# Attention stage: output projection of the first three batches interleaved with the last pair; softmax sums kept per batch; pair output copied between two exponentials

## The edit

The stage of the output projection is gone; its work is done inside the attention's block. The projection's `ps_r` and `ps_y` lie in `ps_s`, which is free once the last pair's maxima are taken. In the last pair TensorE does one piece (of four matmuls) of spreading or projecting among the scores of each step; six of the eight chunks (three batches) start so, and the last two follow the last pair. `SS` holds the sums as 128x128 for each batch, in place of 128x512 for all, with one reciprocal for each batch. The last pair's transfers are issued by two engines, those of the other pairs by one as before, with the sums first. The copy of a pair's output comes after the third of the four exponentials of the next pair's second step, not after the fourth.

```diff
@@ helper
+        def send(engine, i, h):
+            b, hp = pair_of(i)
+            u = i % 2
+            for half in range(2):
+                g, head = 32 * (2 * h + half), 2 * hp + h
+                at = b * N + half * CW
+                row = head * DH + half * CT
+                engine.dma_start(SS[row:row + CT, b, :], oT[g + DH:g + DH + 1, u, :]).then_inc(s_oc[u], 16)
+                engine.dma_start(OT[head * DH:(head + 1) * DH, at:at + CW], oT[g:g + DH, u, :]).then_inc(s_oc[u], 16)
...
@@ vector, behind the maxima
+            def scaled(c): ...   # on = ps_r * OT, waits s_r, s_y
+            def add(c): ...      # X += ps_y, waits s_y
+            def measured(c): ... # statistics of X, waits s_x
+            for u in range(2):
+                dve.wait_ge(s_oc[u], 128 * (B - 1) * HP // 2)
+            for b in range(B - 1):
+                nc.vector.reciprocal(SS[:, b, :], SS[:, b, :]).then_inc(s_rs, 1)
+            scaled(0)
+            for c in range(EARLY):
+                if c + 1 < EARLY:
+                    scaled(c + 1)
+                add(c)
+                measured(c)
+            for u in range(2):
+                dve.wait_ge(s_oc[u], 128 * PAIRS // 2)
+            nc.vector.reciprocal(SS[:, B - 1, :], SS[:, B - 1, :]).then_inc(s_rs, 1)
+            scaled(EARLY)
+            scaled(EARLY + 1)
+            add(EARLY)
+            measured(EARLY)
+            add(EARLY + 1)
+            measured(EARLY + 1)
...
@@ scalar
                     for n in range(4):
                         ...
-                    if s == 1 and i:
-                        evac_out(i - 1)
+                        if s == 1 and n == 2 and i:
+                            evac_out(i - 1)
             evac_out(PAIRS - 1)
+            act.wait_ge(s_oe, PAIRS)
+            send(act, PAIRS - 1, 1)
...
@@ tensor
+            def spread(c, j): ...   # ps_r[:, u, j] <- sel, SS[:, b]; waits s_rs, s_on
+            def project(c, j): ...  # ps_y[:, c % 2, j] <- on, wo; waits s_on, s_x
+            def piece(s, n):
+                if s == 0:
+                    spread(0, n)
+                elif s % 2:
+                    spread((s + 1) // 2, n)
+                else:
+                    project(s // 2 - 1, n)
...
                         by_key(i, s, n)
                         if j < PAIRS:
                             by_query(j, t, n // 2, n % 2)
+                        elif i == PAIRS - 1:
+                            piece(s, n)
                         if n == 1 and PT_ * i + s >= 2:
                             values((PT_ * i + s - 2) // PT_, (s - 2) % PT_)
             values(PAIRS - 1, PT_ - 2)
             values(PAIRS - 1, PT_ - 1)
+            whole(project, 3)
+            whole(spread, 5)
+            whole(project, 4)
+            whole(project, 5)
+            whole(spread, EARLY)
+            whole(spread, EARLY + 1)
+            whole(project, EARLY)
+            whole(project, EARLY + 1)
-def stage_project(nc, sems, W, K, A):
...
```

More of the change, by code:

```diff
@@ L1184, in stage_attention @@
     identb = K["identb"]
-    QT, KT, vx, OT, SS = A["QT"], A["KT"], A["vx"], A["OT"], A["SS"]
+    X, QT, KT, vx, OT, SS = K["X"], A["QT"], A["KT"], A["vx"], A["OT"], A["SS"]
     st = ExitStack()
@@ L1194, in stage_attention @@
         r1 = m.sb("r1", [P, 256])
+        on = m.sb("on", [P, 2, CW])
+        stats = Stats(m, K)
         ps_s = m.ps("ps_s", [P, 2, N])
@@ L1209, in stage_attention @@
         s_oe = m.sem("s_oe")
+        s_rs = m.sem("s_rs")
+        s_r = m.sem("s_r")
+        s_on = m.sem("s_on")
+        s_y = m.sem("s_y")
+        s_x = m.sem("s_x")
+        ps_r = ps_s[:, 0, :].rearrange("p (u n) -> p u n", n=CW)
+        ps_y = ps_s[:, 1, :].rearrange("p (u t d) -> p u t d", u=2, d=D)
+        EARLY = CHUNKS - 2
         block = st.enter_context(nc.Block())
@@ L1218, in out @@
             def out(i):
-                b, hp = pair_of(i)
-                u = i % 2
                 sp.wait_ge(s_oe, i + 1)
[L1222 to L1228, removed]
+                for h in range(2 if i + 1 < PAIRS else 1):
+                    send(sp, i, h)
             def rows(i):
@@ L1295, in _, with scaled, add, measured @@
                                                 negate=True).then_inc(s_mx, 1)
+            def scaled(c):
+                dve.wait_ge(s_r, c + 1)
+                if c >= 2:
+                    dve.wait_ge(s_y, c - 1)
+                nc.vector.tensor_tensor(out=on[:, c % 2, :], in0=ps_r[:, c % 2, :], in1=OT[:, c * CW:(c + 1) * CW],
+                                        op=ALU.mult).then_inc(s_on, 1)
+            def add(c):
+                dve.wait_ge(s_y, c + 1)
+                xc = X[:, c * CT:(c + 1) * CT, :]
+                nc.vector.tensor_tensor(out=xc, in0=ps_y[:, c % 2], in1=xc, op=ALU.add).then_inc(s_x, 1)
+            def measured(c):
+                dve.wait_ge(s_x, c + 1)
+                stats.dve(nc, c * CT, CT)
+            for u in range(2):
[17 more added lines that the diff above has]
+            measured(EARLY + 1)
         @block.scalar
@@ L1374, in values, with spread, project, whole @@
                 last.then_inc(s_pv, 1)
+            def spread(c, j):
+                b, u = c // 2, c % 2
+                if j == 0:
+                    if c == 0:
+                        pe.wait_ge(s_mx, 16 * PAIRS)
+                    pe.wait_ge(s_rs, b + 1)
+                    if c >= 2:
+                        pe.wait_ge(s_on, c - 1)
+                mm = nc.tensor.matmul(ps_r[:, u, j * P:(j + 1) * P], A["sel"][:, u * CT + j, :], SS[:, b, :],
+                                      start=True, stop=True)
+                if j == CT - 1:
+                    mm.then_inc(s_r, 1)
+            def project(c, j):
+                if j == 0:
+                    pe.wait_ge(s_on, c + 1)
+                    if c >= 2:
+                        pe.wait_ge(s_x, c - 1)
+                mm = nc.tensor.matmul(ps_y[:, c % 2, j, :], on[:, c % 2, j * P:(j + 1) * P], A["wo"][:, :],
+                                      start=True, stop=True)
+                if j == CT - 1:
+                    mm.then_inc(s_y, 1)
+            def piece(s, n):
[5 more added lines that the diff above has]
+                    project(s // 2 - 1, n)
+            def whole(of, c):
+                for n in range(CT):
+                    of(c, n)
             for t in range(PT_):
@@ L2402, in program @@
                  "QT": ma.sb("QT", [P, RING, N], BF16), "KT": ma.sb("KT", [P, RING, N], BF16),
-                 "vx": ma.sb("vx", [P, B * H, PT_, DH + 1]), "OT": ma.sb("OT", [P, T]), "SS": ma.sb("SS", [P, CW]),
+                 "vx": ma.sb("vx", [P, B * H, PT_, DH + 1]), "OT": ma.sb("OT", [P, T]), "SS": ma.sb("SS", [P, B, P]),
                  "wo": ma.sb("wo", [P, D]), "sel": ma.sb("sel", [P, CHUNKS, D])}
@@ L2407, in program @@
                 stage_attention(nc, sems, K, A)
-                stage_project(nc, sems, W, K, A)
         if stages[2:] == "...":
@@ L2481, in host_arrays @@
     a["nw"] = c(np.stack([np.tile(np.asarray(i[f"L0_attn_{n}n_w"]), H) for n in "qk"], axis=1))
-    row = np.arange(P).reshape(B, H, 2)
-    a["sel"] = np.zeros((P, CHUNKS, D), np.float32)
-    for ch in range(CHUNKS):
+    a["sel"] = np.zeros((P, 2 * CT, D), np.float32)
+    for k in range(2 * CT):
         for hd in range(D):
-            a["sel"][row[ch // 2, hd // DH, ch % 2], ch, hd] = 1.0
+            a["sel"][hd // DH * DH + k, k, hd] = 1.0
     return a
```

## The computation

```python
def _L0_attn_ref(x, Wq, Wk, Wv, Wo, qn_w, kn_w):
    NUM_HEADS = 16
    B, N, D = x.shape                       # 4, 1024, 128
    H = NUM_HEADS
    Dh = D // H                             # 8
    scale = Dh ** (-0.5)
    ...
    q = rms_norm(proj(Wq), qn_w)
    k = rms_norm(proj(Wk), kn_w)
    v = proj(Wv)
    scores = jnp.einsum('bhnd,bhmd->bhnm', q, k) * scale
    attn = jax.nn.softmax(scores, axis=-1)
    out = jnp.einsum('bhnm,bhmd->bhnd', attn, v)
    out = out.transpose(0, 2, 1, 3).reshape(B, N, D)
    return out @ Wo.T
...
x = x + _L0_attn_ref(_layernorm(x, axis=-1), L0_attn_Wq, ...)
x = x + 0.5 * _L0_ffn_ref(_layernorm(x, axis=-1), ...)
```

## Baseline

| what | before |
|---|---|
| time, median of 3 (range) | 1700.6 us (1699.95 to 1702.44) |
| time of the profiled execution | 1699.78 us |
| span of the profile | 1698.0 us |
| TensorE busy | 1340.8 us (79%) |
| VectorE busy | 1116.0 us (66%) |
| ScalarE busy | 820.7 us (48%) |
| exponentials (L1323), 1024 of 128x512 | 536.0 us, 603 ns each |
| maxima (L1294), 512 of 128x1024 | 606.1 us, 1221 ns each |

### One profiled run, no edit

How to read it: one execution, slowest core, us unless ns; L and a number is a source line. 1 busy time by engine, 2 the same in 40 slices (tenths; PEclk the granted TensorE clock), 3 DMA queues, 4 the chain that set the end, 5 groups by cost and what they waited for, 6 DMA issues and landing times. The chain is left out here.

```text
span 1698.0 us, 25775 instructions
## 1 busy us (share of the span) xinstructions
PE 1340.8 (79%) x8426; PEld 648.7 (38%) x8427; DVE 1116.0 (66%) x2069; ACT 820.7 (48%) x1724; POOL 257.7 (15%) x444
## 2 busy tenths in 40 slices
PE   5989926799999999999999868898974577557665
PEld 5556613111122222222212137576653363334535
DVE  5534467899999999999999544543436646223763
ACT  2222215278888888888888813232215122212512
POOL 0524414121012102200000000601440000000000
PEclk9999969599999999999999985899995788758778
DMA  7111121111211111112121008200111000000001
GB/s 221 36 29 46 47 74 22 12 21 25 26 25 24 25 23 24 23 25 26 25 27 16 6 2 251 84 9 26 47 41 51 10 5 7 0 0 3 1 10 51
DMA packets 53981, 60.51 MB, mean 36 GB/s; under 512 B 14512, under 2 KB 42384, under 8 KB 52592
## 3 DMA queue, kind: packets, MB, share of 16 engines
q1 hardware_dynamic: 49520, 50.12, 14.5%
q0 software_dynamic: 4352, 8.99, 1.6%
HBM read 32.00 MB, written 16.40 MB: 29 GB/s over the span
## 5 line engine op out<-in xcount | busy, mean ns | idle before, releaser
L1294 DVE TENSOR_REDUCE at_negm<-at_ps_s 128x1 f32<-128x1024 f32 x512 | 606.1, 1221 | 43.9 <-PE at_ps_s L1338 37.3
L1323 ACT ACTIVATE at_pT<-at_ps_p 128x512 f32<-128x512 f32 x1024 | 536.0, 603 | 101.4 <-PE at_ps_p L1351 101.3
L1338 PE MATMUL at_ps_s<-a_KT,a_QT 48*128 48x512 bf16 x1024 | 344.4, 396 | 5.6 <-DVE at_negm L1294 3.0
L1351 PE MATMUL at_ps_p<-a_QT,a_KT 50*128 50x512 bf16 x1024 | 315.5, 385 | 35.2 <-ACT at_pT L1323 29.4
L1372 PE MATMUL at_ps_o<-at_pT,a_vx 128*9 128x512 f32 x2048 | 269.4, 598 | 21.0 <-ACT at_oT L1311 21.0
L1351 PEld LDWEIGHTS at_ps_p<-a_QT,a_KT 50*128 50x128 bf16 x1024 | 76.2, 94 | 359.3 <-ACT at_pT L1323 332.1
L1338 PEld LDWEIGHTS at_ps_s<-a_KT,a_QT 48*128 48x128 bf16 x1024 | 75.3, 94 | 92.5 <-DVE at_negm L1294 70.3
L1263 POOL TENSOR_TENSOR at_mp<-at_negm,g_zero 128x16 bf16<-128x16 f32 x32 | 6.9, 215 | 598.1 <-DVE at_negm L1294 443.2
L2276 DVE RECIPROCAL sc_sq<-sc_sq 128x128 f32<-128x128 f32 (+11 forms) x27 | 20.3, 751 | 74.3 <-ACT sc_sq L2246 74.3
L1372 PEld LDWEIGHTS at_ps_o<-at_pT,a_vx 128*9 128x9 f32 x2048 | 31.5, 88 | 81.9 <-issue 43.0
L841 DVE TENSOR_TENSOR fax_gu<-fax_ps_b,fax_sg 128x352 f32<-128x352 f32 x36 | 18.9, 525 | 59.2 <-ACT fax_sg L817 59.2
(11 more groups left out here) (450 smaller groups left out, 2245.3 us busy)
## 6 DMA issues: line engine op xcount, KB each, us to landing
g_xwgu<-xwgu SPq DMA_DIRECT2D x4, 1536.0 KB, 27.6
Hs<-fill SPq DMA_DIRECT2D x2, 2600.0 KB, 10.9
a_QT<-a_parts SPq DMA_DIRECT2D x64, 48.0 KB
a_KT<-a_parts SPq DMA_DIRECT2D x64, 48.0 KB
g_xwd<-xwd SPq DMA_DIRECT2D x4, 768.0 KB, 32.1
g_w<-w SPq DMA_DIRECT2D x2, 1232.0 KB, 15.1
fax_hs<-Hs SPq DMA_DIRECT2D x18, 130.0 KB
fbx_hs<-Hs SPq DMA_DIRECT2D x18, 130.0 KB, 2.1
```

The costliest lines, as they stand in the source:

```text
L1294: nc.vector.tensor_reduce(out=negm[:, u, at:at + 1], in_=ps_s[:, h, :], axis=AX.X, op=ALU.max, negate=True).then_inc(s_mx, 1)
L1323: nc.scalar.activation(pT[:, (PT_ * i + s) % 3 * 4 + n, :], ps_p[:, k % SLOTS, :], ACT.Exp, scale=SCALE).then_inc(s_e, 1)
L1338: mm = nc.tensor.matmul(ps_s[:, h, half * CW:(half + 1) * CW], QT[r, i % RING, t * P:(t + 1) * P], KT[r, i % RING, half * CW:(half + 1) * ...
L1351: nc.tensor.matmul(ps_p[:, k % SLOTS, :], KT[r, i % RING, s * P:(s + 1) * P], QT[r, i % RING, half * CW:(half + 1) * CW], start=True, stop ...
```

## Expected

Three things were taken to set the time: TensorE's stall in each pair, the last pair's length and the serial tail. 15 + 18 - 5 = 28 us off gave 1672.5 us, between 1663 and 1683 us.

## Timing with the edit

New time over old: 0.9888, so faster.

| | time, median of four (range) | ratio to the kernel before, 95% interval |
|---|---|---|
| before | 1701.32 us (1699.95 to 1702.44) | |
| after | 1681.83 us (1680.06 to 1684.66) | 0.9888 [0.9873, 0.9904] |

The change takes 19.5 us off. The profiled execution of after took 1682.68 us, its span is 1680.6 us.

What follows compares the result with a forecast made beforehand.

Steps and rivals of the forecast that it cites:

- the last pair: Last pair of the attention: four projection matmuls add about 1.05 us, a step grows from 2.4 to about 3 us, 5 us lost.
- the tail: From last copy to last statistics, 34 us before: two chunks left after the change, ending near 1002.5, 18 us gained.
- The stall at the copy: TensorE's 0.68 us wait in each pair for ScalarE's output copy: about 0.5 us less, 15 us off over about 30 pairs.
- The way to a slower kernel that was named first: In each pair, the late fourth exponential holds back scores reusing its buffer: 0.5 us a pair, 15 us lost.
- the pieces and a colder TensorE: In last pair and tail, interleaved pieces and the colder TensorE after them eat the tail's gain, adding up to some 10 us.

## Afterwards

### Why the prediction was right in its direction and short in one term

The kernel became 19.5 us faster (1701.3 to 1681.8 us) where 28 us were forecast, to 1672.5 us; the time lies within the range of 1663 to 1683 us, near its end, because the range was wide enough to take in the term that failed. Of the 8.5 us between forecast and time, the last pair makes 6.3 and the tail 1.1. The main cause of the gain is the earlier copy of a pair's output. With that one edit alone in the kernel before, the time was 1686.3 us: 15.0 of the 19.5 us. All the rest, the projection moved into the attention, brought 4.5 us.

**The stall at the copy: 15 us off, forecast and measured.** The prediction said that TensorE waits 0.68 us in each pair for ScalarE's copy of the value sums, and that a copy one exponential earlier would take about 0.5 us of that away. After the change the wait is 0.19 us (5.6 us in all, where it was 21.0), a pair takes 19.74 us in place of 20.22, and the attention up to the last pair is 15.5 us shorter. The way to a slower kernel that was named first, the late fourth exponential holding back the scores that reuse its buffer, did not occur: the pairs got shorter by as much as TensorE's wait.

**The last pair: 5 us forecast, 11.3 us measured. This term failed.** The prediction took the 1.05 us that four projection matmuls take in a row, added it to the nearly 2 us for which TensorE was busy in a step, and got 3 us a step. A step took 3.92 us. The price came from a row in which such matmuls follow one another. Here each stands alone among score tiles, and going over to it and back costs some 0.3 us, four times a step. With the four projection matmuls of a step in a row, and nothing else changed, a step took 3.13 us and the kernel 1674.9 us, 7.0 us less and 2.4 us from the forecast; its last pair was 5.5 us longer than before the change and its tail 18.0 us shorter, where 5 and 18 us had been forecast. So the sum of TensorE's own work was nearly right, and what was missing is the price of alternating. What that price comes from is not shown.

**The tail: 18 us forecast, 16.9 us measured.** The prediction had VectorE finish the early chunks, then the last batch's reciprocal, then two chunks. VectorE finished the early chunks 6.9 us after the last copy, where 7.2 us had been forecast. What follows was put at 9 us and took 10.4 us: TensorE had been idle for 3.5 us when the last reciprocal let it go on, its granted clock stood at 0.50 in the next 4 us, and the last two spreads took 3.78 us, where a pair of spreads behind the last scores took 2.05 us at full clock in the kernel without pieces among the scores. After the change the clock was still 0.51 from 996 to 998 us. With the four matmuls of a step in a row it was back at 1.00 some 4 us behind the reciprocal's start (0.57 from 986 to 990 us, 1.00 from 990 to 996), and the same part took 9.3 us (985.94 to 995.27). Without any of them among the scores it took 9.3 us as well. TensorE had been idle for 3.5 us ahead of this part in all three; why the clock came back later in one of them is not shown. The prediction had named the pieces and a colder TensorE as what might eat the tail's gain, some 10 us in all; the last pair took 6.3 us and the tail 1.1 us more than its sum had for them.

**What the interleaving itself brought.** The prediction counted it as 18 off and 5 on. Half of the tail's gain needs no interleaving: with all early chunks behind the last pair, begun while the last transfers are still being issued, the tail was 8.5 us shorter than before the change (27.2 against 35.7 us), the last pair 22.9 us long, and the kernel took 1678.7 us, which is 3.1 us less than with the projection among the scores. The Trainium skill's page "Perfetto Trace Analysis", section "Optimization Strategy", says that where the most-contended engine changes over time, interleaving the regimes may improve performance. This case shows both sides: one matmul at a time it lost 3.1 us against no interleaving, four at a time it gained 3.8 us (1678.7 to 1674.9 us).

### What to carry to other kernels

Price work that is put between other work by the pattern in which it will stand, not by the mean of a row in which it follows its own kind: here a 128x128 matmul of 0.22 us took 0.52 us with the two changes around it. Put such work in as few and as long runs as buffers allow. And look first at a short wait that recurs in each turn of the long loop: 0.5 us at 31 turns was worth three times as much as the whole rebuilt projection in the form that it had first (15.0 against 4.5 us).

### What the runs showed of the hardware that was not expected

Going from 16-bit score tiles (50 rows of weights) to a 32-bit 128x128 matmul of the projection (128 rows) and back cost TensorE some 0.30 us at full clock, while within a run of such matmuls one passed in 0.22 us. Leaving such a run for the value sums, which are 32-bit with 128 rows of weights too, cost the same as leaving it for a score tile (0.42 us for a single matmul either way), and going from spreads to projections, both 128x128, cost nothing (0.90 us for four). The profile shows no idle time for it: in the last pair after the change PE counts as busy for 20.00 of 20.00 us. Only the distances between starts show it.

The Trainium skill's page "TensorE: Matmul & The Clock Gate", section "The mechanism", says that a weight load overlaps matmuls in flight only when their row groups differ, or when it goes to the background weight buffer. Neighbouring matmuls of the projection use the same 128 rows, so by the row groups alone their loads would not be hidden either. They were: the loads lasted 0.19 us each, and an instruction began every 0.11 us. So the row groups by themselves do not explain the price of a change.

After the change TensorE's granted clock was 1.00 (2.4 GHz) from 986 to 990 us and 0.50 (1.2 GHz) from 992 to 996 us, behind 3.5 us without a matmul. A chain of short dependent steps at the end of a stage pays for that: what follows the last reciprocal took 10.4 us so, and 9.3 us in the two kernels in which the clock came back sooner, behind the same 3.5 us.
